# Edge logits in two alternating sets of PSUM banks, and running maxima and exponentials in SBUF, in a graph network's attention layers

**Trace summary.** How to read it: one execution, slowest core, us unless ns; L and a number is a source line. 1 busy time by engine, 2 the same in 40 slices (tenths; PEclk the granted TensorE clock), 3 DMA queues, 4 the chain that set the end, 5 groups by cost and what they waited for, 6 DMA issues and landing times. The chain is left out here.

```text
span 11272.9 us, 87085 instructions
## 1 busy us (share of the span) xinstructions
PE 5148.4 (46%) x22750; PEld 3595.7 (32%) x22750; DVE 5980.7 (53%) x8070; ACT 3008.4 (27%) x4424; POOL 6800.4 (60%) x6468
## 2 busy tenths in 40 slices
PE   2444444443333333433333334233333358888887
PEld 2333333332222222322222223222222245555554
DVE  4443434443444454534444444444454558888887
ACT  1323223233232232323232323232332331111110
POOL 5554555545656566456656564656566538888887
PEclk8666666666666566666666666666666669999998
DMA  4332333332333333323333332233333335555554
GB/s 137 105 103 97 110 99 103 105 116 57 100 94 104 94 104 95 92 69 104 95 101 98 94 104 76 85 96 103 94 104 95 100 92 94 95 91 97 96 93 83
DMA packets 780498, 1091.38 MB, mean 97 GB/s; under 512 B 501053, under 2 KB 543663, under 8 KB 778659
## 3 DMA queue, kind: packets, MB, share of 16 engines
q1 hardware_dynamic: 453902, 862.82, 22.4%
q0 software_dynamic: 322624, 224.55, 14.2%
q10 hardware_dynamic: 3916, 3.40, 0.1%
HBM read 610.39 MB, written 479.85 MB: 97 GB/s over the span
## 5 line engine op out<-in xcount | busy, mean ns | idle before, releaser
L730 POOL DMA_INDIRECT xg<-h_tab,idx x4968 | 4752.8, 957 | 3571.1 <-DVE idx L988 1889.9
L988 DVE COPY idx<-idx_full 128x24 int32 x208 | 37.2, 179 | 4109.1 <-ACT zl L895 4091.7
L800 PE MATMUL turn<-ident,den 128*128 128x128 f32 x2592 | 493.0, 334 | 3366.6 <-ACT st_all L903 3207.2
L1293 POOL DMA_INDIRECT acc<-vm,tgt x1026 | 1596.2, 1556 | 383.8 <-issue 300.8
L891 ACT ACTIVATE u<-zl,attrB 128x512 f32<-128x512 f32 (+1 forms) x672 | 748.6, 1121 | 3424.6 <-remote 2887.4
L800 PEld LDWEIGHTS turn<-ident,den 128*128 128x128 f32 x2592 | 394.3, 220 | 3416.5 <-ACT st_all L903 3251.0
L785 PEld LDWEIGHTS zl<-ident,xg 128*128 128x128 f32 x5184 | 976.9, 255 | 1164.6 <-issue 1036.4
L785 PE MATMUL zl<-ident,xg 128*128 128x128 f32 x5184 | 990.0, 338 | 642.2 <-issue 539.1
L781 PE MATMUL zl<-ea,attrW 128*128 128x512 f32 (+1 forms) x1008 | 759.0, 847 | 796.1 <-DVE rx L1001 726.9
L903 ACT ACTIVATE st_all<-turn 128x512 f32<-128x512 f32 (+1 forms) x1344 | 746.8, 576 | 426.0 <-PE turn L800 336.8
L1542 DVE TENSOR_TENSOR spreadz<-turn,hi_hot 128x2560 f32<-128x2560 f32 x270 | 762.7, 2825 | 66.1 <-ACT gh L1427 28.3
(11 more groups left out here) (259 smaller groups left out, 7359.5 us busy)
## 6 DMA issues: line engine op xcount, KB each, us to landing
sums<-st_all SPq DMA_DIRECT2D x208, 1536.0 KB
ea<-feat SPq DMA_DIRECT2D x158, 768.0 KB
srcB<-src_flat SPq DMA_DIRECT2D x108, 768.0 KB
rp<-run_pen SPq DMA_DIRECT2D x210, 384.2 KB
xg<-h_tab,idx POOLq DMA_INDIRECT x4968
run_head<-zeros SPq DMA_DIRECT2D x216, 192.0 KB
hd<-run_head SPq DMA_DIRECT2D x108, 384.0 KB
ea<-in_edge_attr_dram SPq DMA_DIRECT2D x104, 384.0 KB
```

Of the source, the lines that this page charges most:

```text
L730: g_.indirect_dma_start(xg[b][:, k, h, :], None, h_tab[:, :], bass.IndirectOffsetOnAxis(ap=idx[b][:, h, k:k + 1] if small is None else idx ...
L800: ins = pe.transpose(ps[6 + (b + r) % 2][:, j * P:(j + 1) * P], sum_v[:, gr * gt + j, :], ident[:, :])
L1293: g_.indirect_dma_start(acc[i][:, :], bass.IndirectOffsetOnAxis(ap=tgt[b][:, t_:t_ + 1], axis=0), vm[b][:, t_, :], None, compute_op=ALU.ad ...
```

**Old kernel.**

| what | before |
|---|---|
| time, median of 3 runs | 11275.98 us (11267.93 to 11279.95) |
| the profiled execution's own time | 11274.62 us |
| its span in the profile | 11272.9 us |
| PE (TensorE matmul) busy | 5148.4 us, 46% |
| DVE (VectorE) busy | 5980.7 us, 53% |
| ACT (ScalarE) busy | 3008.4 us, 27% |
| POOL (GpSimd) busy | 6800.4 us, 60% |

**Task.**

```python
def _genconv(x, src, dst, ea, W1, b1, lg, lb, W2, b2, t):
    m = jax.nn.relu(x[src] + ea) + EPS
    logits = m * t
    mx = jax.ops.segment_max(logits, dst, num_segments=N)
    e = jnp.exp(logits - mx[dst])
    denom = jax.ops.segment_sum(e, dst, num_segments=N)
    alpha = e / denom[dst]
    agg = jax.ops.segment_sum(m * alpha, dst, num_segments=N)
    h = agg + x
    h = h @ W1 + b1
    h = jax.nn.relu(_ln(h, lg, lb))
    return h @ W2 + b2
...
    for i in range(1, L):                      # L = 4 layers, N = 5000 nodes, D = 64
        h = jax.nn.relu(_ln(x, normG[i], normB[i]))
        h = _genconv(h, src, dst, ea, ...)
        x = x + h
```

**Change tried.** The logits of windows with an even number use the banks of `zl`, those with an odd number the banks of `rx`; TensorE's wait is for the difference of two windows earlier. The running maxima, the differences and the exponentials move from `rx` in PSUM to a new SBUF tile `runs`; room for it comes from `src_i`, which becomes a view of `segmax`.

```diff
+            runs = sb("runs", [P, W], F32, c)
+            z = [zl, rx]
...
-            src_i = sb("src_i", [ROWS, W], I32, c)
+            src_i = segmax[0:ROWS, :].bitcast(I32)
...
-            Z0, U0, L0, M0, S0, BP0, BS0, A0, D0 = 2 * NG, NG, 2, 2, 2, 2 * BU, BU + 1, 2, 1
+            Z0, U0, L0, M0, S0, BP0, BS0, A0, D0 = 2 * NG, NG, 2, 2, 2, 2 * BU, BU + 1, 2, 2
...
-                        pe.wait_ge(diff_ok, g + D0)
+                        pe.wait_ge(diff_ok, g - 1 + D0)
...
-                            pe.matmul(ps[gr][:, 0:gt * P], attrW[:, :], (at if first else turned)[b][:, gr, 0:gt * P],
+                            pe.matmul(ps[NG * b + gr][:, 0:gt * P], attrW[:, :], (at if first else turned)[b][:, gr, 0:gt * P],
...
-                                ins = pe.matmul(ps[gr][:, j * P:(j + 1) * P],
+                                ins = pe.matmul(ps[NG * b + gr][:, j * P:(j + 1) * P],
...
-                                         ps[gr][:, 0:gt * P].rearrange("c (k p) -> c k p", p=P), ACT.Relu, bias=attrB[:, 0:1]
+                                         ps[NG * b + gr][:, 0:gt * P].rearrange("c (k p) -> c k p", p=P), ACT.Relu, bias=attrB[:, 0:1]
...
-                        a.activation(zl[:, 0:width], u[b][:, 0:width], ACT.Identity, bias=tcur[:, 1:2], scale=tcur[:, 0:1]
+                        a.activation(z[b][:, 0:width], u[b][:, 0:width], ACT.Identity, bias=tcur[:, 1:2], scale=tcur[:, 0:1]
...
-                        a.activation(rx[:, 0:width], rx[:, 0:width], ACT.Exp, scale=-1.0).then_inc(ex_ok, 1)
+                        a.activation(runs[:, 0:width], runs[:, 0:width], ACT.Exp, scale=-1.0).then_inc(ex_ok, 1)
...
-                        link(v.tensor_tensor_scan(rx[:, 0:width], rp[b][:, 0:width], zl[:, 0:width], carry[:, 0:1], ALU.min, ALU.max))
+                        link(v.tensor_tensor_scan(runs[:, 0:width], rp[b][:, 0:width], z[b][:, 0:width], carry[:, 0:1], ALU.min, ALU.max))
...
-                        v.tensor_tensor(rx[:, 0:width], segmax[:, 0:width], zl[:, 0:width], ALU.subtract).then_inc(diff_ok, 1)
+                        v.tensor_tensor(runs[:, 0:width], segmax[:, 0:width], z[b][:, 0:width], ALU.subtract).then_inc(diff_ok, 1)
```

More of the change, by code:

```diff
@@ L994, in window @@
                             next_lists(w + 2, b)
-                        link(v.tensor_tensor_scan(rx[:, 0:width], rp[b][:, 0:width], zl[:, 0:width], carry[:, 0:1], ALU.min, ALU.max))
-                        v.tensor_tensor_scan(segmax[:, 0:width][:, ::-1], rp[b][:, 1:width + 1][:, ::-1], rx[:, 0:width][:, ::-1], -BIG,
+                        link(v.tensor_tensor_scan(runs[:, 0:width], rp[b][:, 0:width], z[b][:, 0:width], carry[:, 0:1], ALU.min, ALU.max))
+                        v.tensor_tensor_scan(segmax[:, 0:width][:, ::-1], rp[b][:, 1:width + 1][:, ::-1], runs[:, 0:width][:, ::-1], -BIG,
                                              ALU.min, ALU.max).then_inc(max_ok, 1)
@@ L1006, in window @@
                         v.wait_ge(back_ps, BU * (g - 1) + BP0)
-                        v.tensor_tensor_scan(den[b][:, 0:width], keep[b][:, 0:width], rx[:, 0:width], start2[:, 0:1],
+                        v.tensor_tensor_scan(den[b][:, 0:width], keep[b][:, 0:width], runs[:, 0:width], start2[:, 0:1],
                                              ALU.mult, ALU.add).then_inc(den_ok, 1)
-                        link(v.scalar_tensor_tensor(out=rx[:, 0:width], in0=u[b][:, 0:width], scalar=EPS, in1=rx[:, 0:width],
+                        link(v.scalar_tensor_tensor(out=runs[:, 0:width], in0=u[b][:, 0:width], scalar=EPS, in1=runs[:, 0:width],
                                                     op0=ALU.add, op1=ALU.mult))
-                        v.tensor_tensor_scan(num[b][:, 0:width], keep[b][:, 0:width], rx[:, 0:width], start2[:, 1:2],
+                        v.tensor_tensor_scan(num[b][:, 0:width], keep[b][:, 0:width], runs[:, 0:width], start2[:, 1:2],
                                              ALU.mult, ALU.add).then_inc(sums_ok, 1)
```

**After the run.** The edit saved 3.0% of the run time.

After the change the kernel takes 10941.21 us (median; 10936.8 to 10948.59), against 11280.8 us for the kernel before in the same runs: a ratio of 0.9699, with a 95% interval from 0.9689 to 0.971. The profiled execution took 10961.51 us, its span 10959.8 us.

What follows compares the result with a forecast made beforehand. The prediction took each full window to be bound by its cycle of gathers, last `u`, logits and list, which stays; only some 30 us in short windows and layers' ends would go, giving 11246 us, range 11060 to 11310 us.

Steps and rivals of the forecast that it cites:

- The wait that goes is 18 us off the end of the path: TensorE's 4.82 us wait for VectorE's subtraction: removing it, at most 1003 us over 208 full windows, gains nothing there.
- The cycle of gathers, last `u`, logits and list stays: Full windows: 24 gathers, ScalarE's last `u`, logits, VectorE's list copy, GpSimd idle 7.93 us; said to remain, at 37.86 us.
- the sums were not what it waited for: ScalarE's last `u` starts at 5029.23 though TensorE's sums are ready at 5011.44; an unnamed release, not the sums, holds it.
- way to a much faster kernel: The unnamed release before ScalarE's last `u` does hang on TensorE's sums: 4.82 us in 208 windows, giving 10273 us.
- the short windows and the layers' ends: Four short windows of each layer and layers' ends, with fewer gathers in the way: about 2 us in 16 windows, some 30 us.
- Scans that read and write SBUF alone slow GpSimd's gathers: Strongest way to a slower kernel: VectorE's scans slow GpSimd's descriptor work, 50 ns in each of 4968 gathers, 248 us, 11524 us.

**Why the time came out where it did, and where the prediction failed.**

**The main cause.** The kernel became 3% faster (11280.8 to 10941.2 us) because three of VectorE's four scans, now with both inputs in SBUF, hold up some of GpSimd's gathers, and because TensorE's sums, which came late while gathers were issued without a break, then come in time. Nearly all of it lies in the first layer, whose window fell from 44.3 to 37.9 us (303 of 313 us). Held gathers cost GpSimd 1592 us more, but it had stood 1890 us waiting for lists, at the end of a chain of late sums, logits and list copy. Three runs bear this out. With only the move to SBUF made, and the second set of banks undone, the ratio was 0.9702 [0.9686, 0.9718] against 0.9699 for the whole change. With the kernel before left as it was, and three useless VectorE scans with two SBUF inputs added to each window, it became 404 us faster (0.9646). With GpSimd made to pause 3.3 us after every eight gathers, and VectorE left alone, the wait for lists went too (in the layers 1836.2 to 19.1 us), and the first layer became 150 us faster, though the kernel as a whole was 3.2% slower, since GpSimd then had 40 us of its own work a window.

**"The wait that goes is 18 us off the end of the path": right for the kernel as changed.** The prediction said that the 4.82 us that TensorE had waited for VectorE's subtraction would not show in the time. With that wait put back into the changed kernel, it took 10959.9 us instead of 10941.2: 19 us, not 4.82 us in each of 208 windows. There TensorE waits for the gathers' landing. Where gathers were hardly held (scans over a PSUM copy of the logits, second set of banks kept), the kernel still took 10931.3 us, and its first-layer window fell from 44.3 to about 40.0 us. So the second set of banks may be worth something by itself, of much the same size; it was not measured without a few held gathers. The two gains don't add: the move alone, on one set of banks, came to a ratio of 0.9702, and the whole change to 0.9699. Whether TensorE's wait was off the path in the kernel before, where the sums were late, is therefore not shown.

**"The cycle of gathers, last `u`, logits and list stays": the step that failed.** The cycle did not stay; GpSimd no longer waits for a list at all. The prediction saw that ScalarE's last `u` started some 4 us after the last gather and was held by a release without a name, and took that for a fixed tail: "the sums were not what it waited for". They were: that activation waits for the semaphore which TensorE raises after its sums, and in the kernel before that update came at 5029.21 us, 18 us after the end that the profile models for the sums. The delay hung on the gathers being issued without a break, and with some of them held ScalarE's wait without a name fell from 2747 us over the layers to 5 us. The prediction did name the true release, as its way to a much faster kernel, but priced it by TensorE's wait of 4.82 us in every window, which is not what made the sums late. That the window of the later layers is 37.9 us before and after is a coincidence of two different sums: gathers, late sums and list before; 24 × 1.26 us of gathers and 7.7 us of held time after. That is why those layers did not move (2185.5 and 2184.3 us), as forecast, but for another reason; that the forecast held there is luck. Of the 30 us forecast for the short windows and the layers' ends at most 10 us are there: the stretches from the second, third and fourth layer's start are 1.2, 7.3 and 1.6 us shorter.

**One window stood for all: the second failure.** The forecast of some 30 us rested on one window of the third layer. In the first layer, where TensorE also has the edge features to transpose, the late sums cost more: matmuls of 0.37 us came about 2 us apart, ScalarE waited 24.19 us for transposes, and two groups of sums were still to do after the last gather. The window took 44.3 us there. It fell to 37.9 us, 6.4 us × 52 windows = 333 us, and the layer by 303 us, of the span's 313. The layers' lengths in the trace of the kernel before (2441 us for the first, 2185 and 2189 us for the next) would have shown that the first layer had 250 us that the others had not.

**Scans that read and write SBUF alone slow GpSimd's gathers: the mechanism was there, its size and its sign were not.** The prediction named this as the way to a slower kernel, 50 ns a gather, 248 us. It was 320 ns a gather, 1592 us in all, as a few gathers held for 2 to 3 us each rather than all a little. It was paid out of idle time, since GpSimd had stood 1890 us waiting for lists, and it made the sums come in time. It was perhaps not quite free: with the differences and exponentials back in PSUM, and the backward scan alone holding gathers, the kernel took 10862.8 us, 78 us less.

**What stays open.** Why TensorE's sums end late while GpSimd issues gathers back to back was not settled. The runs show the coupling from both sides (gathers held or spaced, sums in time; gathers free, sums late), not its mechanism. Nor is it clear how much of a break is enough, and a row of gathers is not all there is to it. In the changed kernel the last sums of a third-layer window end at 5037.68, 11 unheld gathers after a held one, and ScalarE starts at 5037.72. In the kernel before, the first sums of a window are in time ten gathers into the row, and those that end two gathers later come 7 us late (5009.69 and 5016.61). With only the backward scan holding gathers, the windows after the first layer were a mixture of short and long ones.

**What to carry to other kernels.**

Before a change is costed, compare the periods of several stages: one quiet window is not the kernel, and a layer that is 250 us longer than its like is the first place to look for time. A wait without a name that ends just after another engine has finished a long row of issues may hang on that engine: read in the kernel which semaphore the waiting instruction waits for, and put a pause into the row. And contention on an engine with idle time is not a loss by itself: look at what that engine waits for, and what its work does to others, before adding the held time to the total.

**What the runs showed of the hardware.**

- A GpSimd indirect gather that begins under a VectorE scan with two SBUF inputs lasts until some 0.8 us after the scan's end: 4.04 us for one begun 0.09 us into a scan of 3.36 us. With one input in PSUM the same scans did not touch it (0.95 us). A subtraction of 1.76 us with two SBUF inputs held one too (2.24 instead of 0.95 us; on average about 1 us a window).
- In the kernel before, which issued gathers every 1.26 us without a break, the last sums of a window reached ScalarE 18 us after the end of their records (5011.44 and 5029.23), and in the first layer matmuls of 0.37 us started about 2 us apart. With three or four gathers in 24 held, or three pauses of 3.3 us, ScalarE followed the last sums at once (5037.68 and 5037.72 in the changed kernel). With about one in 24 held, sums came 25 us late again (5269.47 and 5294.65).
- Slowing one engine gained time: over 2000 us of useless VectorE work made the kernel 404 us faster.
